# One attention state per batch, at token 512, in place of three, with the preamble's coefficient chain placed among the attention steps

## What was changed

There is one boundary left, at token 512. The own blocks now reach over a whole half: each key tile of 128 tokens meets all later queries of its half, in three steps (tile 0; tile 1; tiles 2 and 3), and only the second half has a past step. The state of a batch and group of heads is one sum over four token tiles, gathered in PSUM in two pieces of 256 tokens, and ScalarE copies it out; VectorE's additions are gone. A batch has 28 attention steps in place of 24, and the squared scores have five buffers in place of four. The preamble keeps the first projections and the weights' transposes; the coefficient chain, phi and the states of the first batch go among its attention steps. The buffer that holds the source of the zero fill of `dist` now shares its words with phi's output, so that the first phi waits for the fill; the buffer for `W_exp` shares with the attention's output.

```diff
-LEAD, LAST, AHEAD, SOON, ASIDE = 9, 8, 4, 4, 1
-CHUNK = 256
-CPH, TPC = HALF // CHUNK, CHUNK // P
-STATES = L // CHUNK - 1
-ROUND = CPH + 1
+LEAD, LAST, AHEAD, SOON, ASIDE = 8, 8, 4, 4, 1
+PIECES = 2
+TPC = HALF // P // PIECES
+OWN = ((0,), (1,), (2, 3))
-A_PAIRS = 4
+A_PAIRS = 5
...
-    out = []
-    for qc in range(L // HALF):
-        chunks = range(qc * CPH, (qc + 1) * CPH)
-        for g in range(NG):
-            out += [(g, qc, "own", (c,)) for c in chunks] + [(g, qc, "past", tuple(c for c in chunks if c))]
-    return out
+    return [step for qc in range(L // HALF) for g in range(NG)
+            for step in [(g, qc, "own", tiles) for tiles in OWN] + [(g, qc, "past", ())] * (qc > 0)]
 
 
 def blocks_of(step):
 
-    g, qc, what, chunks = step
+    g, qc, what, tiles = step
     if what == "past":
-        return [(c - 1, (c - chunks[0]) * CHUNK, c * CHUNK, CHUNK) for c in chunks]
+        return [(None, 0, qc * HALF, HALF)]
     out, col = [], 0
-    for kt in range(chunks[0] * TPC, (chunks[0] + 1) * TPC):
-        n = (chunks[0] + 1) * CHUNK - kt * P
-        out.append((kt, col, kt * P, n))
-        col += n
+    for t in tiles:
+        out.append((qc * (HALF // P) + t, col, qc * HALF + t * P, HALF - t * P))
+        col += HALF - t * P
     return out
...
-        t, q, v, k = turns(b, 1), qk(b, 1), values(b, 1), ktok(b, 2)
+        t, q, v, k = turns(b, 1), qk(b, 1), values(b, 1), ktok(b, 1)
-        now = flat(state(b, 1, g) + (phi(b, 1, g + 2) if g < 2 else []) for g in range(NG)) + [("mixe", b, 1)] if b == 0 else []
-        return (t + q[:1] + w[:1] + now[:2] + q[1:2] + w[1:] + now[2:4] + s[:3] + q[2:3] + now[4:5] + s[3:4] + q[3:] + now[5:] + k[:1] + phi(b, 2, 0)
-                + phi(b, 2, 1) + s[4:7] + v[:1] + turn_c(b, 1) + k[1:] + s[7:9] + v[1:] + state(b, 2, 0) + phi(b, 2, 2) + s[9:] + x[:2]
-                + state(b, 2, 1) + phi(b, 2, 3) + x[2:4] + [("extra", b, 1)] + state(b, 2, 2) + x[4:] + state(b, 2, 3) + [("mixe", b, 2)]
-                + [("pause",)] * 2 + turn_c(b, 2))
+        return (t + q[:1] + w + state(b, 0) + phi(b, 1)[:1] + q[1:2] + s[:4] + phi(b, 1)[1:] + q[2:3] + s[4:7] + k[:1] + q[3:] + state(b, 1) + s[7:9] + k[1:]
+                + phi(b, 2)[:1] + v[:1] + s[9:] + phi(b, 2)[1:] + x[:2] + v[1:] + state(b, 2) + phi(b, 3)[:1] + x[2:4] + phi(b, 3)[1:] + [("extra", b)] + x[4:]
+                + state(b, 3) + [("mixe", b), ("pause",), ("turn_c", b), ("turn_e", b)])
...
-        t, q, v, k0, k1, x = turns(n, 0), qk(n, 0), values(n, 0), ktok(n, 0), ktok(n, 1), half("x", n, 1)
+        t, q, v, k, x = turns(n, 0), qk(n, 0), values(n, 0), ktok(n, 0), half("x", n, 1)
-        return (t + q[:2] + w[:1] + k0[:1] + phi(n, 0, 0) + phi(n, 0, 1) + w[1:] + q[2:3] + s[:3] + q[3:] + s[3:4] + v[:1] + k0[1:] + s[4:7]
-                + state(n, 0, 0) + phi(n, 0, 2) + v[1:] + state(n, 0, 1) + phi(n, 0, 3) + k1[:1] + s[7:9] + [("extra", n, 0)] + state(n, 0, 2) + s[9:]
-                + state(n, 0, 3) + [("mixe", n, 0)] + phi(n, 1, 0) + k1[1:] + x[:3] + turn_c(n, 0) + phi(n, 1, 1) + x[3:4] + state(n, 1, 0) + phi(n, 1, 2)
-                + x[4:] + state(n, 1, 1) + phi(n, 1, 3) + [("pause",)] + state(n, 1, 2) + [("pause",)] + state(n, 1, 3) + [("mixe", n, 1)])
+        return (t + q[:1] + w[:1] + q[1:2] + w[1:] + q[2:3] + s[:4] + q[3:] + s[4:7] + v[:1] + k[:1] + x[:2] + s[7:9] + v[1:] + k[1:] + x[2:4] + s[9:]
+                + phi(n, 0)[:1] + x[4:] + phi(n, 0)[1:])
...
-    k0, k1, links = ktok(0, 0), ktok(0, 1), chain(0)
-    plan = n0[:4] + n1[:2] + n0[4:] + t + [("coef", 0), ("coef", 1)] + q[:2] + [("bits",)] + k0[:1] + phi(0, 0, 0) + phi(0, 0, 1)
-    plan += q[2:3] + [("coef", 2)] + q[3:] + k0[1:] + v[:1] + n1[2:] + links[:1] + v[1:] + links[1:2] + [("idle", 2)]
-    plan += state(0, 0, 0) + phi(0, 0, 2) + links[2:3] + [("idle", 2)] + wexp[:2] + links[3:4] + state(0, 0, 1) + phi(0, 0, 3) + k1[:1] + wexp[2:]
-    plan += links[4:5] + [("idle", 2), ("extra", 0, 0)] + links[5:6] + state(0, 0, 2) + [("idle", 2)] + links[6:] + both(0)
-    start = state(0, 0, 3) + [("mixe", 0, 0)] + phi(0, 1, 0) + k1[1:] + turn_c(0, 0) + phi(0, 1, 1)
+    plan = n0[:4] + n1[:2] + n0[4:] + t + [("coef", 0), ("coef", 1)] + q[:2] + [("bits",)] + v[:1] + [("coef", 2)] + wexp[:2] + q[2:3] + wexp[2:] + q[3:]
+    plan += n1[2:] + v[1:] + [("idle", 2)] + both(0)
+    start = ktok(0, 0) + phi(0, 0)
...
-    mid = ns // 2
-    plan += flat(spread(steps[:mid], start + blend(first_fill(0), fold)))
+    mid = NG * len(OWN)
+    plan += flat(spread(steps[:mid], start + blend(first_fill(0), chain(0) + fold)))
...
-        ZERO = ONT[:, 0, 0:FILL]
-        WE = A
+        WE = ONT.rearrange("p g t -> p (g t)").rearrange("p (k h) -> p k h", k=KD)
-        CT = view(STATES * NH * VW).rearrange("p (c h e) -> p c h e", c=STATES, h=NH)
-        CE = view(STATES * P).rearrange("p (c r) -> p c r", c=STATES)
-        EX = view(L - CHUNK)
+        CT = view(NH * VW).rearrange("p (h e) -> p h e", h=NH)
+        CE = view(P)
+        EX = view(HALF)
+        ZERO = PHI.rearrange("p u t h f -> p (u t h f)")[:, 0:FILL]
...
+                cols = [col for _, col, _, _ in blocks_of(steps[n])]
+                if len(cols) == 1:
+                    blk, lanes = A[:, pair % A_PAIRS, :, 0:P], [[0, 2]]
+                else:
+                    blk, lanes = A[:, pair % A_PAIRS].rearrange("p j (t q) -> p j t q", q=P)[:, :, 0:cols[1] // P + 1:cols[1] // P], [[0, 2], [0, 2]]
                 pool.affine_select(out=blk, in_=blk, compare_op=ALU.is_ge, fill=0.0, base=0,
-                                   pattern=[[0, 2], [0, TPC], [1, P]], channel_multiplier=-1).then_inc(s_mask, 1)
+                                   pattern=lanes + [[1, P]], channel_multiplier=-1).then_inc(s_mask, 1)
...
+                if unit == 0:
+                    pool.wait_ge(s_zero, 16)
                 if unit >= 2:
-                    pool.wait_ge(s_ready, ready(*states[unit - 2]))
+                    old_b, old_c, old_g = phis[unit - 2]
+                    if old_c == PIECES - 1:
+                        pool.wait_ge(s_ready, ready("state", old_b, old_g))
+                    else:
+                        pool.wait_ge(s_begun, state_of[old_b, old_g] + 1)
...
+                    if s == 1 and h == 0:
+                        nc.scalar.activation(KF[:, m], psW[:, bank(*u)], ACT.Copy)
...
-                elif kind == "state" and u[2] == 0:
-                    _, b, c, g = u
+                elif kind == "state":
+                    _, b, g = u
                     act.wait_ge(s_ready, ready(*u))
                     nc.scalar.activation(XS[:, g], psW[:, bank(*u), 0:FEAT], ACT.Copy).then_inc(s_free[bank(*u)], 1)
...
+                    _, b = u
+                    nc.scalar.activation(CT, psW[:, bank(*u)].rearrange("p (h e) -> p h e", e=32)[:, :, 0:VW], ACT.Copy
                                          ).then_inc(s_free[bank(*u)], 1)
...
-                if kind in ITEM_KINDS and kind not in ON_SCALAR and not (kind == "state" and u[2] == 0) and not (kind == "up" and u[1] % 2 == 0) and not (kind == "out" and on_both(*u[1:])):
...
-                elif kind == "state" and u[2]:
-                    _, b, c, g = u
-                    if g == 0:
-                        dve.wait_ge(s_free[bank("turn_e", b, c - 1)], made("turn_e", b, c - 1))
-                    nc.vector.tensor_tensor(out=XS[:, g], in0=XS[:, g], in1=got[:, 0:FEAT], op=ALU.add).then_inc(freed, 1)
...
-                if n % ROUND == 0 and a == 0:
+                if n in first_of and a == 0:
 
                     pe.wait_ge(s_stack[r % RINGS], 16 * 2 * len(Q_PART) * (r // RINGS + 1))
...
-                g, qc, what, chunks = steps[n]
+                g, qc, what, tiles = steps[n]
-                if n % ROUND == 0:
+                if n in first_of:
...
                     for kt, col, q0, N in blocks_of(steps[n]):
                         for j in range(GH):
                             ins = nc.tensor.matmul(sums[32 * j:32 * j + VW, q0 - h0:q0 - h0 + N], V1[:, kt, GH * g + j],
-                                                   A[:, (2 * G + j // 2) % A_PAIRS, j % 2, col:col + N],
-                                                   start=n % ROUND == 0 and kt == chunks[0] * TPC, stop=False)
+                                                   A[:, (2 * G + j // 2) % A_PAIRS, j % 2, col:col + N], start=n in first_of, stop=n in last_of and kt == qc * TT // 2 + tiles[-1])
                 else:
                     if g == 0:
-                        pe.wait_ge(s_free[bank("extra", b, qc)], made("extra", b, qc))
-                        for c in chunks:
-                            for turn in ("turn_c", "turn_e"):
-                                pe.wait_ge(s_free[bank(turn, b, c - 1)], made(turn, b, c - 1))
-                    for c, col, q0, N in blocks_of(steps[n]):
-                        for j in range(GH):
```

(110 more changed lines are left out.)

32 lines of the change are left out of this document (12 added, 20 removed).

## The program it belongs to

```python
phi = lambda x: (x[..., :, None] * x[..., None, :]).reshape(*x.shape[:-1], f * f)   # f = 16
def step(carry, inp):                      # chunks of 64 tokens, carry S = sum phi(k) v, z = sum phi(k)
    S, z = carry
    pq, pk, qi, ki, vi = inp
    A = jnp.einsum('bhcf,bhsf->bhcs', qi, ki) ** 2 * mask       # causal mask
    o = (einsum('bhcf,bhfd->bhcd', pq, S) + einsum('bhcs,bhsd->bhcd', A, vi)) \
        / (einsum('bhcf,bhf->bhc', pq, z) + A.sum(-1) + EPS)[..., None]
    return (S + einsum('bhcf,bhcd->bhfd', pk, vi), z + pk.sum(2)), o
x = x + attn(layernorm(x)) @ Wo
x = x + align(ctx, layernorm(x))           # squared distances, warping path, sum of aligned rows
x = x + ffn(layernorm(x))                  # W_exp, butterfly, gelu, butterfly, W_con
```

## The kernel as it stood

| what | value |
|---|---|
| time, median of 3 (lowest to highest) | 914.09 us (913.92 to 914.58) |
| the profiled execution's own time; its span | 909.81 us; 907.9 us |
| granted TensorE clock, mean | 0.902 |
| busy: TensorE, its weight loads | 725.1 us (80%), 438.4 us |
| busy: VectorE, ScalarE, GpSimd | 557.7, 308.2, 312.0 us |
| chain that ended last, shares | VectorE 41%, TensorE 40%, issue 7%, ScalarE 5%, DMA 3%, GpSimd 3% |
| state products, busy (L1610) | 36.5 us |
| past scores (L1498), busy | 34.5 us |
| past products, busy (L1528 and L1533) | 32.2 and 30.1 us |
| squares on ScalarE (L1015), busy | 145.0 us |

### One profiled run, no edit

One profiled execution on the slowest core, in us unless ns is written; L12 is line 12 of the kernel. 1 busy time (PEld: TensorE's weight loads), 2 busy tenths in 40 slices (PEclk: granted clock), 3 DMA queues, 4 the chain that ended last, 5 costly groups with the idle time before them and its releaser, 6 DMA issues.

```text
span 907.9 us, 14948 instructions
## 1 busy us (share of the span) xinstructions
PE 725.1 (80%) x5135; PEld 438.4 (48%) x5135; DVE 557.7 (61%) x2030; ACT 308.2 (34%) x531; POOL 312.0 (34%) x526
## 2 busy tenths in 40 slices
PE   7787688867878869858833874686999996899998
PEld 5543444434535435524411442353558476558667
DVE  6625677334579746479997998734689986430000
ACT  2144344524444525533521342344340320241220
POOL 5963626472554572814553143112001000200100
PEclk9899879979999989968965987778999998999999
DMA  5553123222223312322220222224153124100001
GB/s 195 159 182 111 38 91 98 75 84 70 94 63 127 93 38 83 101 65 94 70 76 9 85 78 70 65 52 90 26 115 57 20 42 69 17 1 24 23 3 44
DMA packets 78902, 65.65 MB, mean 72 GB/s; under 512 B 24607, under 2 KB 76499, under 8 KB 78827
## 3 DMA queue, kind: packets, MB, share of 16 engines
q1 hardware_dynamic: 71403, 54.22, 20.3%
q0 software_dynamic: 5344, 8.39, 4.9%
q10 hardware_dynamic: 2080, 2.10, 0.7%
HBM read 37.17 MB, written 27.50 MB: 71 GB/s over the span
## 4 chain that ended last, share of the span: by engine, by line
DVE 41%; PE 40%; issue 7%; ACT 5%; DMA 3%; POOL 3%; DVEq 0%; ACTq 0%; POOLq 0%; SPq 0%
PE psW L1746 7%; PE psS L1736 6%; DVE FOLD L1239 4%; DVE FOLD L1181 4%; PE psO L1517 3%; PE psW L1588 3%; PE psS L1494 3%; PE psW L1645 3%; PE psO L1528 2%; ACT ARENA L1015 2%; DVE XX L1320 2%; PE psW L1610 2%; PE psO L1533 2%; DVE FOLD L1178 2%; DVE FOLD L1237 2%
## 5 line engine op out<-in xcount | busy, mean ns | idle before, releaser
L1015 ACT ACTIVATE ARENA<-psS 128x768 f32<-128x768 f32 (+2 forms) x192 | 145.0, 808 | 211.6 <-PE psO L1517 91.3
L896 POOL TENSOR_SCALAR_AFFINE_SELECT ARENA<-ARENA 128x512 f32<-128x512 f32 x128 | 88.8, 701 | 262.9 <-ACT ARENA L1015 260.6
L1746 PE MATMUL psW<-W2E,ARENA 128*128 128x256 f32 x512 | 111.7, 379 | 1.8 <-DVE X L1359 1.4
L1746 PEld LDWEIGHTS psW<-W2E,ARENA 128*128 128x128 f32 x512 | 96.7, 189 | 17.5 <-DVE X L1359 1.8
L1610 PE MATMUL psW<-ARENA 128*17 128x136 f32 x768 | 36.5, 314 | 75.8 <-DVE ARENA L1352 39.6
L915 POOL TENSOR_TENSOR ARENA<-ARENA 128x448 f32<-128x448 f32 x96 | 96.3, 1026 | 0.0
L1588 PE MATMUL psW<-XX,ARENA 128*128 128x512 f32 x128 | 66.4, 636 | 16.4 <-ACT XX L998 8.8
L1108 ACT ACTIVATE ARENA<-psS,BEFF 128x512 f32<-128x512 f32 x64 | 43.7, 687 | 89.7 <-PE psS L1736 89.7
L1494 PE MATMUL psS<-ARENA 96*128 96x256 bf16 (+1 forms) x512 | 70.0, 267 | 4.1 <-ACT ARENA L1015 4.1
L1610 PEld LDWEIGHTS psW<-ARENA 128*17 128x17 f32 x768 | 19.5, 104 | 92.0 <-DVE ARENA L1352 41.8
L1517 PE MATMUL psO<-ARENA 128*17 128x256 f32 (+1 forms) x1024 | 61.1, 362 | 2.8 <-POOL ARENA L896 2.8
(11 more groups left out here) (192 smaller groups left out, 1276.0 us busy)
## 6 DMA issues: line engine op xcount, KB each, us to landing
ARENA<-qk_parts SPq DMA_DIRECT2D x384, 64.0 KB, 2.2
qk_parts<-ARENA SPq DMA_DIRECT2D x32, 384.0 KB, 2.5
X<-in_x POOLq DMA_DIRECT2D x3, 1024.0 KB, 6.7
dist<-ARENA SPq DMA_DIRECT2D x1, 2560.0 KB, 8.1
MORE<-dist SPq DMA_DIRECT2D x16, 160.0 KB, 2.2
out<-X ACTq DMA_DIRECT2D x2, 1024.0 KB, 4.6
out<-BIAS POOLq DMA_DIRECT2D x2, 1024.0 KB, 9.4
out<-ARENA POOLq DMA_DIRECT2D x8, 256.0 KB, 4.2
```

The source lines that it names most:

```text
L896: pool.affine_select(out=blk, in_=blk, compare_op=ALU.is_ge, fill=0.0, base=0, pattern=[[0, 2], [0, TPC], [1, P]], channel_multiplier=-1). ...
L1015: nc.scalar.activation(A[:, (2 * G + a) % A_PAIRS, :, 0:N], psS[:, a, :, 0:N], ACT.Square).then_inc(s_sq, 1)
L1746: ins = nc.tensor.matmul(sums, HGE[:, h, m, c:c + P], W2E[:, m, 0:D], start=m == 0, stop=m == HT - 1)
```

## Forecast, written ahead of the run

No single engine was taken to bound the kernel: TensorE waits on short chains before 400 us, VectorE sets the pace from about 408 to 545 us. Terms of +1, about zero, -3 and -5 us sum to -7 us: 907 us, range 897 to 922.

## Timing with the edit

Faster: a run takes 3.9% less time than it did.

The kernel after takes 877.03 us (median of 4 runs, 875.68 to 878.32), the kernel before 914.0 us on the same chip: ratio 0.9607, interval 0.957 to 0.9644.

The account below looks back on a forecast made before the run.

Parts of the forecast that it names:

- a third less phi on GpSimd: On GpSimd: it loses a third of phi, 32 us at the largest line alone, so masks come sooner: -3 us.
- The additions on VectorE: On VectorE: 32 state adds of 289 ns and eight sums go, half of it in the alignment's stretch: -5 us.
- VectorE in the alignment's stretch: From about 408 to 545 us, where VectorE sets the pace: half of its lost adds and sums lies there, within -5 us.
- the start: Before and in the first steps: attention begins some 13 us earlier, nearly lost to the zero fill's wait: net +1 us.
- TensorE's work: Own blocks grow, by about half of +47 and +41 us, against a third of past products, past scores and state products: about zero.
- The rival of a slower kernel: Wider TensorE blocks cost full proportion, 44 us more, a third showing, with more squares on ScalarE: 922 us; chance of slower 0.29.

## Afterwards

### Why the prediction was wrong: it read the state products' busy time and not the idle time before them

The change made the kernel 37 us faster (914.0 to 877.0 us); the forecast was 7 us. The main cause is phi on GpSimd, of which the change computes eight units per batch in place of twelve. In the kernel before, TensorE, which takes its list in order, stood before the state products until phi was done, and VectorE's instructions that ran beside phi took longer. With the long work of a third of phi left out of the kernel before, and nothing else, the time was 887.8 in place of 914.8 us; with phi's two long products computed twice in the kernel after, it was 917.1 us and the whole gain was gone.

- *The step that failed: a third less phi on GpSimd, worth -3 us because the masks come sooner.* The -3 us were estimated without a working. The work was right and its path was wrong. TensorE's waits for masks before the own products were 2.8 us in all; phi is waited for by the state products. The row of the state products had it: 36.5 us busy, and 75.8 us idle before them, of which the prediction counted only the busy part. The 19.4 us named "issue" in that row are phi: in the trace each of these nine products starts 0.1 us behind phi's last operation. With TensorE's waits for phi and its features taken away and phi computed in full, the kernel before took 887.5 us, 26 us less. That is more than 19.4 us because the waiting cost the clock as well: in the second half of batch 0 the granted clock rose from 0.86 to 1.00 without the wait, and TensorE did the same work in 50.6 in place of 60.5 us. All of this was gained ahead of the alignment, and the 26 us are for all of phi's units, not for the third that the change leaves out.
- *The additions on VectorE, forecast at -5 us together with a few sums.* Mis-sized as well, by a factor of about two: the prediction counted their own time and not TensorE's wait for them. With ScalarE copying every state, the kernel before gained 8.8 us; with VectorE copying the states, the kernel after lost 12.6 us for 4.6 us of copies, because TensorE waits until VectorE, in its own order, reaches them. But TensorE's 39.6 us behind the additions were worth far less than they look: 36.2 us of them lay in the alignment, where VectorE sets the pace. The two causes together, tried without the new blocks, the new steps or the earlier start, took 881.5 us: ratio 0.9665 (0.962 to 0.9709), the change's being 0.9607 (0.957 to 0.9644).
- *VectorE in the alignment's stretch.* The prediction counted only VectorE's fewer instructions there, about half of the -5 us. The kernel aligns two batches at a time, and the first such stretch, where VectorE is busy nine tenths of the time, fell from 197.2 to 180.7 us in the change: 16.5 of the 33.4 us by which the two profiled spans differ. Only 10 of the 32 additions lay in it, 2.8 us of work. By the estimate below the larger part, some 11 us, is that the instructions left are shorter. Same groups, by shape, in that stretch, before and after:

```profile
L1178 DVE TENSOR_TENSOR FOLD<-FOLD 128x40 f32<-128x40 f32 x63 | 19.3, 306 | 1.7
L1320 DVE TENSOR_SCALAR XX<-X,MV,RS 128x256 f32<-128x256 f32 x16 | 8.5, 586 | 0.1
...
L1337 DVE SCALAR_TENSOR_TENSOR ARENA<-psW,ARENA 128x512 f32<-128x512 f32 x8 | 5.4, 680 | 1.6 <-ACT ARENA L1008 1.4
```

```profile
L1182 DVE TENSOR_TENSOR FOLD<-FOLD 128x40 f32<-128x40 f32 x63 | 14.9, 237 | 1.3
...
L1324 DVE TENSOR_SCALAR XX<-X,MV,RS 128x256 f32<-128x256 f32 x16 | 5.8, 418 | 0.1
L1341 DVE SCALAR_TENSOR_TENSOR ARENA<-psW,ARENA 128x512 f32<-128x512 f32 x8 | 5.4, 675 | 0.9 <-ACT ARENA L1012 0.8
```

  The row minimum goes from 306 to 237 ns and the normalisation from 586 to 418 ns; the one that reads PSUM stays (680 and 675 ns). One by one, in the kernel before (phi's two long products on GpSimd, a row minimum that starts beside the second, and one with GpSimd idle):

```profile
461.96 2.20 POOL L915 TENSOR_TENSOR ARENA<-ARENA 128x448 f32<-128x448 f32 x2
463.23 0.99 DVE L1178 TENSOR_TENSOR FOLD<-FOLD 128x40 f32<-128x40 f32 x1
...
466.31 0.20 DVE L1178 TENSOR_TENSOR FOLD<-FOLD 128x40 f32<-128x40 f32 x1
```

  An estimate from the trace, each VectorE instruction's time beyond the median of its kind with GpSimd idle, gives 27.9 us in the stretch before and 17.0 us after, and 29.3 us with phi's products doubled in the kernel after. With a third of phi left out the stretch was 192.4 us, with ScalarE draining the states 191.4 us, with both 184.5 us, and with phi's products doubled in the kernel after 194.5 us; without TensorE's waits for phi, but with phi in full, it stayed at 199.9 us. The Trainium skill (GPSIMD Engine Reference, Specifications) says that GpSimd shares its SBUF interfaces with VectorE and contends with VectorE's instructions that have two SBUF inputs or run in a two-port mode. The trace agrees for the row minimum, which has two SBUF inputs (0.99 us beside phi's product, 0.20 us alone), and for the instruction with a PSUM operand, which does not change; in which mode the normalisation runs no run here shows.
- *Right in the main: the start.* Attention was to begin at about 36 us, GpSimd to stand for the zero fill until about 63 us, and the third step's products to come at about 72 us. Attention began at 36.99 us and GpSimd went on at 64.47 us; the third step's masks came at 71.92 us, but its products only at 80.06 us. That the masks came when forecast is partly luck: the fill landed later, and a phi piece took 3.5 us and not 4.3 us. TensorE idled 21.1 us there, and the first half of batch 0 ended 17.2 us later than before, which the second half more than made up: batch 0 as a whole ended at 197.4 in place of 203.6 us. The net of +1 us that was forecast for the start was not tested by itself, so what the stall costs in the end stays open.
- *Right in the sum by luck, wrong in its terms: TensorE's work, "about zero".* Busy time went from 725.1 to 723.2 us. But the wider own scores and products grew by 39 and 35 us, over four fifths of their proportion, where the prediction took half of it without a row that shows it; the past products (62.3 to 35.6 us), past scores (34.5 to 20.0 us) and state products (36.5 to 21.5 us) fell by more than their third.
- *The rival of a slower kernel*, that the wider blocks cost their full proportion and the squares on ScalarE show in every step, named nearly the right size and the wrong result: TensorE's busy time did not grow, and ScalarE's 53 us more of squares (145.0 to 198.1 us) show as 16.5 us of idle time before the scores (4.1 us before).

Open is how the 37 us split exactly. The two causes overlap, and the kernel after still waits 15.4 us for phi before its state products (19.4 us before), so its gain ahead of the alignment, 13.6 us, is not accounted for wait by wait. The new order of the steps, the fifth buffer for the scores and the earlier start were not tried alone; with the two causes alone the kernel took 881.5 us, so on balance these changed little (4.5 us, and the intervals overlap).

### What to carry to other kernels

Read a group's idle time, and not only its busy time, when a change removes or thins it: on an engine that takes its work in a fixed order, a small product that waits for a slow producer stops everything behind it, and thinning the producer can pay far more than the product's own time: here 27 us for a third of phi, against 12 us of TensorE's time in a third of the state products. Where the profile says "issue" before a group that is known to wait for a semaphore, look in the timeline for an instruction of another engine that ends just before each start. Then ask which engine bounds the stretch: ahead of the alignment a wait of TensorE was worth its length and the clock, and in the alignment, where VectorE sets the pace, taking away the waits for phi gained nothing. There, ask instead what the producer does to VectorE's instructions beside it.

### What the runs showed of the hardware

After a stretch in which TensorE waited for phi several times, 1 to 4 us each, the granted clock fell from 1.00 to a mean of 0.57 over the next 10.8 us, and the same 16 products took 1.11 in place of 0.66 us; without those waits the clock of the whole half stayed at 1.00. VectorE's row minimum, with both inputs in SBUF, and its normalisation were held up by phi's long product on GpSimd (1.0 us) until that product ended. In the kernel before, the row minimum took 199 ns on average with GpSimd idle and 883 to 992 ns in the five cases that began in the product's first third, and ended 53 to 59 ns behind it; the normalisation took 407 ns alone and 1079 to 1182 ns in the eleven cases that ran from a product's start to its end, and ended 147 to 153 ns behind it. Not every instruction that reads SBUF alone was held up: the statistics (128x256 f32) took 412 ns alone and 411 ns beside phi's long product. Neither was the one with a PSUM operand, 687 and 691 ns in the kernel after.
